# First experts in groups of 128 slots with resident second weights; in-degree counts in the attention loop

## The chip, the cores and the metric

The kernel runs on one core of a Trainium2 chip. The metric is the device time of one execution in microseconds (us); of several executions the median counts. On its engines: TensorE multiplies (PE, its weight loads are shown apart as PEld), VectorE is DVE, ScalarE is ACT, GpSimd is POOL, SyncE is SP and issues most transfers.

## What is computed

```python
x = x + gat(layernorm(x), edge_index)        # 6250 nodes x 256, 200000 edges, 8 heads
# top-2 of 8 experts, hidden width 512, gelu
xn = layernorm(x) * gamma + beta
w, idx = softmax(top_k(xn @ Wr + br, 2))
x = x + sum_e (gelu(xn @ W1[e] + b1[e]) @ W2[e] + b2[e]) * w_full[..., e]
x = x + gnn(layernorm(x), edge_index)        # 1/sqrt(in_deg), 1/sqrt(out_deg) on each edge
x = x + moe_top1(layernorm(x))               # 8 experts, hidden 1024, relu, capacity
```

`in_deg` of the third step is how often a node stands as a source in the edge list, plus one for its own loop.

## The kernel before, in words

The program is a row of blocks, each with its own instruction stream for every engine and a barrier behind it. All times of order inside a block are set by semaphores, and each engine's stream is in order.

**Edge lists and tables** (`edge_lists`, `edge_tables`) turn the edge list into block rows in DRAM. Among them are two lists of each edge's source, split as `hi = src // 128` and `lo = src % 128`, stored as `T.hi` and `T.lo`.

**The attention loop** (`gat_edges`, L1143) has 104 slots, each for 16 tiles of 128 edges. POOL issues 16 indirect gathers of 128 rows per slot (L1291), into a ring of four buffers. A gather into a buffer waits until the sums of the slot four before are done (semaphore `sc`). ACT builds one-hot matrices, DVE runs the chain of scans and exponents (`totals`, `carries`, `maxima`, `exponents`), multiplies the messages (L1421) and adds each window's sum (`add`, L1441); PE makes the sums (`scatter`, L1529) and the target terms (`dst_terms`, L1537), which wait for DVE's L1402.

**The rows stage** (`AttentionRows`, `rows_and_logits`) divides, adds, normalizes and makes the router's logits. Its SP queue also writes zeros over the whole of `y1`, the DRAM buffer that the experts' rows are later scattered to (`zero_fill`).

**Routing** (`route`, L2434) picks the two experts of each token, ranks the tokens of each expert, and builds the table of slots with 98 pairs of one-hots on DVE (L2597, L2598) and 98 products on PE. POOL has nothing to do in it.

**The first experts** (`experts`, L2639) take 56 groups of 256 slots; each expert's tokens are padded to whole groups. Per group: SP loads the expert's `W1`, `b1`, `W2`, `b2` by a register that holds the expert's number (two buffers); POOL gathers 2 x 128 rows of the normalized tokens (L2697) and scatters 2 x 128 result rows (L2704); PE turns the rows (L2729), makes the hidden product with a 128x128 piece of `W1` held and 256 slots streamed through it (L2739), and the output product with 128 slots' hidden values held and 256 columns of `W2` streamed (L2749). The piece of `W1` that is held takes every FC-th column (FC = 4), 16 bytes apart:

```python
last = pe.matmul(ph[:, f % 2, 0:tok], w1s[:, b, c, f:F:FC], xT[:, b, c, :],
                 start=c == 0, stop=c == 1)
```

An f32 product is run as two passes, each with its own weight load, so 8 products of a group show as 16 instructions. On PE the order is `hidden` of group t-1, `turn` of group t, `outs` of group t-1: the output product follows its own gelu with only the turn between.

Beside the experts, `DenseTables` (L693) runs two things for the third step, on the same engines: it gathers 62 sets of 128 part rows (L755, POOL), subtracts a code (L786, DVE), turns them on PE in f32 (L809) and stores them; and it counts sources: DVE compares 16 columns of `hi` and `lo` with an iota (L775, two comparisons of 128x2048 and 128x784 bf16), and PE sums the products of these one-hots (L798, 16 products of 49 columns per step, two steps per group), 112 steps in all.

## Time and profile before

| | |
|---|---|
| median of 3 runs | 5165.58 us (5165.16 to 5166.62) |
| the profiled execution's own time | 5160.36 us |
| its span | 5158.5 us |
| attention loop (first to last gather and its sums) | 193.5 to 2312.8 us |
| rows stage | 2312.8 to 2411.4 us |
| routing | 2411.4 to 2489.4 us |
| first experts | 2489.4 to about 3046 us |

The span is what the profiler saw of the profiled execution; the execution's own time is 1.9 us more. Busy times are per engine, so they say which engine is nearly full in a stage, while the waits and the timeline say which wait ends last.

### The profile page before, as it was taken

The numbers are of one execution on the slowest core, as the hardware profiler recorded it, in microseconds if no ns is written. First come the engines' busy times: TensorE is split into PE (matmuls) and PEld (weight loads), VectorE is DVE, ScalarE is ACT, GpSimd is POOL, SyncE is SP. The second block draws the span as 40 slices with busy tenths as digits, with TensorE's granted clock in tenths as the row PEclk, the third lists the DMA queues.
The fourth block names the chain that finished last, engine by engine and source line by source line (L and its number), as shares of the span: only waits on it lengthen the run. The fifth ranks groups of instructions, "written<-read, shape, count | busy, mean of one in ns | idle before, by whom it ended". The sixth has DMA issues, their size and how long they took to land. (4 is left out here: it accounts for less than half of the span.)

```text
span 5158.5 us, 87040 instructions
## 1 busy us (share of the span) xinstructions
PE 4148.6 (80%) x27330; PEld 3007.9 (58%) x27331; DVE 3458.9 (67%) x7608; ACT 1653.8 (32%) x2854; POOL 2326.2 (45%) x2329
## 2 busy tenths in 40 slices
PE   3477777777777777765899965699999999958998
PEld 2355555555555555545688853466665666657787
DVE  6366666656666665667655557899998999764444
ACT  1233333333333333323122236333333333231211
POOL 1377777777777777752466630000000000024553
PEclk9677777877777777775999986899999999958999
DMA  4766666666666666644466653454554545453432
GB/s 122 190 168 170 164 173 164 171 165 167 169 164 173 164 173 164 166 121 185 141 197 203 196 167 109 90 91 91 93 90 84 94 88 95 77 194 113 136 121 87
DMA packets 950329, 733.54 MB, mean 142 GB/s; under 512 B 706952, under 2 KB 835523, under 8 KB 948055
## 3 DMA queue, kind: packets, MB, share of 16 engines
q1 hardware_dynamic: 834187, 426.96, 32.3%
q0 software_dynamic: 109264, 296.24, 21.4%
q10 hardware_dynamic: 6652, 7.32, 0.5%
q8 instruction: 143, 2.34, 0.2%
q14 instruction: 83, 0.68, 0.0%
HBM read 485.13 MB, written 92.37 MB: 112 GB/s over the span
## 5 line engine op out<-in xcount | busy, mean ns | idle before, releaser
L1291 POOL DMA_INDIRECT gat_rows<-h_rows,gat_sources x1664 | 1579.1, 949 | 509.2 <-issue 485.2
L1529 PE MATMUL gat_sum_ps<-gat_rows,gat_onehot 128*128 128x265 f32 x3328 | 1171.3, 511 | 4.3 <-DVE gat_rows L1421 3.9
L1529 PEld LDWEIGHTS gat_sum_ps<-gat_rows,gat_onehot 128*128 128x128 f32 x3328 | 794.3, 251 | 192.3 <-issue 4.3
L2211 ACT CAST gnn_z<-build_ps 128x392 bf16<-128x392 f32 x992 | 479.7, 485 | 756.2 <-PE build_ps L2226 755.9
L2235 PE MATMUL back_ps<-zb_pieces,gnn_z 128*128 128x384 bf16 x3038 | 634.6, 325 | 0.0
L2257 PE MATMUL front_ps<-x_res_wide,front_rows 128*128 128x448 bf16 x2604 | 619.2, 352 | 0.0
L2152 DVE TENSOR_TENSOR onehot_low<-dense_codes,dense_iota_bf 128x2048 bf16<-128x2048 bf16 x496 | 602.9, 1216 | 1.8 <-PE build_ps L2226 1.7
L2131 POOL DMA_INDIRECT front_rows<-zf_piece_rows,vrow_nodes x62 | 58.8, 948 | 1154.8 <-PE front_ps L2257 1144.6
L1421 DVE TENSOR_TENSOR gat_rows<-gat_rows,gat_numerators_ps 128x1024 f32<-128x1024 f32 x416 | 502.0, 1207 | 0.0
L2226 PEld LDWEIGHTS build_ps<-onehot_high,onehot_low 128*128 128x128 bf16 x7936 | 352.8, 98 | 190.8 <-issue 44.2
L2739 PE MATMUL moe_hidden_ps<-moe_rows_T,moe_w 128*128 128x256 f32 (+1 forms) x1408 | 457.9, 481 | 3.2 <-DMA moe_b<-in_L_ffn_b 1.2
L1367 DVE TENSOR_TENSOR_SCAN gat_running<-gat_flags,gat_turned_ps 128x128 f32<-128x128 f32 x104 | 43.7, 420 | 608.8 <-PE gat_turned_ps L1502 608.8
L2749 PE MATMUL moe_out_ps<-moe_w,moe_hidden 128*128 128x256 f32 x1920 | 433.3, 383 | 12.3 <-ACT moe_hidden L2766 11.9
L1441 DVE TENSOR_TENSOR x_res_wide<-x_res_wide,gat_sum_ps 128x265 f32 x832 | 355.4, 427 | 94.9 <-DVE x_res_wide L1441 90.6
L2739 PEld LDWEIGHTS moe_hidden_ps<-moe_rows_T,moe_w 128*128 128x128 f32 x1408 | 378.0, 322 | 68.7 <-issue 9.2
L2226 PE MATMUL build_ps<-onehot_high,onehot_low 128*128 128x49 bf16 x7936 | 373.7, 188 | 49.5 <-DVE onehot_high L2152 41.6
L2749 PEld LDWEIGHTS moe_out_ps<-moe_w,moe_hidden 128*128 128x128 f32 x1920 | 358.8, 190 | 75.1 <-issue 25.3
L2766 ACT ACTIVATE moe_hidden<-moe_hidden_ps,moe_b 128x256 f32<-128x256 f32 (+1 forms) x352 | 194.1, 551 | 551.6 <-PE moe_hidden_ps L2739 551.6
L2235 PEld LDWEIGHTS back_ps<-zb_pieces,gnn_z 128*128 128x128 bf16 x3038 | 263.2, 97 | 150.7 <-issue 1.2
L2164 DVE TENSOR_TENSOR gnn_z<-gnn_z,front_ps 128x448 f32<-128x448 f32 x434 | 267.0, 615 | 82.9 <-PE front_ps L2257 81.6
L2257 PEld LDWEIGHTS front_ps<-x_res_wide,front_rows 128*128 128x128 bf16 x2604 | 223.1, 97 | 140.3 <-issue 1.2
L1309 ACT ACTIVATE gat_numerators_ps<-gat_exponents 128x128 f32<-128x128 f32 x104 | 29.3, 281 | 849.0 <-DVE gat_exponents L1414 642.0
(375 smaller groups left out, 5583.2 us busy)
## 6 DMA issues: line engine op xcount, KB each, us to landing
moe_w<-in_L_ffn_W SPq DMA_DIRECT2D x112, 512.0 KB
gat_targets<-gat_step_targets SPq DMA_DIRECT2D x104, 512.0 KB
moe_w<-in_L_ffn_w SPq DMA_DIRECT2D x32, 1024.0 KB
gat_rows<-h_rows,gat_sources POOLq DMA_INDIRECT x1664
gat_flags<-gat_tile_flags SPq DMA_DIRECT2D x104, 128.0 KB
normal_rows<-moe_xn_all SPq DMA_DIRECT2D x14, 896.0 KB, 5.6
mid_taken<-moe_rows_out SPq DMA_DIRECT2D x14, 896.0 KB, 7.4
moe_rows_out<-slot_zeros SPq DMA_DIRECT2D x24, 512.0 KB
```

What stands on the lines that cost most here:

```text
L1291: pool.indirect_dma_start(out=g[:, b, t, :], out_offset=None, in_=T.h[:, :], in_offset=bass.IndirectOffsetOnAxis(ap=idx[:, b, t:t + 1], ax ...
L1421: dve.tensor_tensor(rows[:, :, :, 0:HD], rows[:, :, :, 0:HD], pW[:, n * PART:(n + 1) * PART, :].unsqueeze(3).to_broadcast([P, PART, H, HD] ...
L1441: dve.tensor_tensor(window(w), window(w), po[:, s % BANKS, 0:W], ALU.add).then_inc(ad, 1)
L1529: last = pe.matmul(po[:, s % BANKS, 0:W], o[:, b, s * SUB + t, :], g[:, b, s * SUB + t, :], start=t == 0, stop=t == SUB - 1)
L2152: last = dve.tensor_tensor(out[:, n, :, :, :], ct[:, k % SLOTS, a, at].rearrange("p (u t) -> p u t", t=HITS).unsqueeze(2) .to_broadcast(sh ...
L2164: dve.tensor_tensor(yfT[:, at:at + CN], yfT[:, at:at + CN], pf[:, n, 0:CN], ALU.add).then_inc(ya, 1)
L2211: nc.scalar.copy(AT[:, k % 2, :, CHUNK * c:CHUNK * (c + 1)], pb[:, c % 2, 0:CHUNK * NT].rearrange("p (u h) -> p h u", u=CHUNK)).then_inc(a ...
L2226: last = pe.matmul(pb[:, c % 2, u * NT:(u + 1) * NT], ol[:, n, i, :, t], oj[:, n, i, :, t], start=True, stop=True)
L2235: ins = pe.matmul(py[:, (k - 1) % 2, 0:3 * P], AT[:, (k - 1) % 2, h, :], zb3[:, h, :, :].rearrange("p s f -> p (s f)"), start=h == 0, stop ...
L2257: ins = pe.matmul(pf[:, bank, 0:CN], zfv[:, first + s, m * P:(m + 1) * P], AV[:, first + s, chunk * CN:(chunk + 1) * CN], start=n == 0, st ...
L2739: last = pe.matmul(ph[:, f % 2, 0:tok], w1s[:, b, c, f:F:FC], xT[:, b, c, :], start=c == 0, stop=c == 1)
L2749: last = pe.matmul(py[:, q % 2, 0:D], hT[:, f, q * P:(q + 1) * P], w2s[:, b, f, :], start=f == 0, stop=f == FC - 1)
```

## The change

1. `TOK1` goes from 256 to 128, so there are 106 groups of 128 slots instead of 56 of 256.
2. A new function `resident_experts` replaces `experts` for the first expert layer. All eight `W2` and `b1` are loaded once, in the rows stage (`Resident.load`), all eight `b2` at its start. Only `W1` is loaded for each group. The output product of a group is made one group later (`outs` with lag 2), with its `W2` chosen by a register. The hidden product has a bank of its own for each of its four pieces.
3. The 62 part-row gathers move from the experts into routing, on POOL (`gather_parts`). In the experts the codes of the first 62 groups are cast to bf16 and turned in bf16.
4. The counts leave the experts. In the attention loop each of the 104 slots makes one step: two comparisons on DVE at the slot's start, 16 products on PE after the slot's fourth sum (`COUNT = 3`), one addition of 128x49 on DVE. `hi` and `lo` are now one DRAM tensor `T.halves` of 104 x 16 columns, filled up with a number that matches nothing. SP loads 16 columns per slot.
5. `y1` is no longer zeroed; only its 22 pad rows per choice are.

```diff
-TOK1 = 256
+TOK1 = 128
...
@@ gat_edges, SP, slot @@
                 if a >= RING:
+                    sp.wait_ge(co, n - (RING - 1) + 2)
+                    sp.nop(nofuse=True)
+                sp.dma_start(hl[:, b, :, :], T.halves[:, :, bass.ds(n * CH, CH)]).then_inc(cl[b], 16)
+                if a >= RING:
                     sp.wait_ge(ga[b], i * (16 * TILES))
@@ gat_edges, DVE @@
+            def count_onehots(j, i, a):
+                b = a % RING
+                dve.wait_ge(cl[b], i * 16 + 16)
+                if a:
+                    dve.wait_ge(sc, j * STEPS - (STEPS - COUNT - 1))
+                for out, half, w in ((ohl, 1, P), (ohh, 0, NT)):
+                    shape = [P, CH // 2, w, 2]
+                    last = dve.tensor_tensor(out[:, :, :, :],
+                                             hl[:, b, half, :].rearrange("p (u t) -> p u t", t=2).unsqueeze(2).to_broadcast(shape),
+                                             iob[:, 0:w, :].unsqueeze(1).to_broadcast(shape), ALU.is_equal)
+                last.then_inc(co, 1)
...
+                if s == COUNT:
+                    until(dve, cd, j)
+                    dve.tensor_tensor(C.in_deg[:, :], C.in_deg[:, :], po[:, s % BANKS, W:W + NT], ALU.add).then_inc(cd, 1)
                 dve.tensor_tensor(window(w), window(w), po[:, s % BANKS, 0:W], ALU.add).then_inc(ad, 1)
...
+                if now:
+                    count_onehots(n - 2, i - (1 if a % RING < 2 else 0), a - 2)
                 if chain:
                     totals(n - 1, i - (1 if a % RING == 0 else 0), a - 1)
@@ gat_edges, PE, scatter @@
+                if s == COUNT:
+                    pe.wait_ge(co, j + 3)
+                    for c in range(CH):
+                        last = pe.matmul(po[:, s % BANKS, W:W + NT], ohl[:, c // 2, :, c % 2], ohh[:, c // 2, :, c % 2],
+                                         start=c == 0, stop=c == CH - 1)
                 last.then_inc(sc, 1)
@@ AttentionRows.load @@
-        self.filled = zero_fill(sp, [self.y1[0:2 * self.S.ROWS, :], *self.more], self.zf, self.zs)
+        pads = self.S.ROWS - self.S.N
+        for a in range(2):
+            sp.dma_start(self.y1[a * self.S.ROWS + self.S.N:(a + 1) * self.S.ROWS, :], self.zf[0:pads, :]).then_inc(self.zs, 16)
+        self.filled = 32
+        self.weights.load(sp)
@@ route @@
+            @block.gpsimd
+            def _(pool):
+                gather_parts(pool, S, C, tables, k.parts, k.pg)
@@ resident_experts @@
+            def take(t):
+                if t >= 2:
+                    pool.wait_ge(tp, t - 1)
+                pool.indirect_dma_start(
+                    out=xr[:, t % 2, :], out_offset=None, in_=xn[:, :],
+                    in_offset=bass.IndirectOffsetOnAxis(ap=src_of[:, t:t + 1], axis=0)).then_inc(xl[t % 2], 16)
...
+            def hidden(i, b, t, first):
+                pe.wait_ge(tc, t + 1)
+                pe.wait_ge(wl[b], i * 16 + 16)
+                for f in range(FC):
+                    if not (first and b == 0):
+                        pe.wait_ge(hc, t * FC + (f + 1 - FC))
+                    for c in range(2):
+                        last = pe.matmul(ph[:, f, 0:P], w1s[:, b, c, f:F:FC], xT[:, b, c, :],
+                                         start=c == 0, stop=c == 1)
+                    last.then_inc(hp, 1)
+
+            def outs(i, b, t, first):
+                e = expert.at(2, b)
+                pe.wait_ge(hc, t * FC + FC)
+                if not first:
+                    pe.wait_ge(yc, t - 1)
+                for f in range(FC):
+                    last = pe.matmul(py[:, b, 0:D], hT[:, b, f, :], W.w2[:, bass.ds(e, 1), f, :].rearrange("p a d -> p (a d)"),
+                                     start=f == 0, stop=f == FC - 1)
+                last.then_inc(yp, 1)
+
+            pe.wait_ge(side.ir, 1)
+            pe.wait_ge(W.wl, W.full)
+            phased(pe, groups, [(1, None, hidden), (1, S.SUPER, side.turn(pe)), (0, None, turn), (2, None, outs)], 2, expert.fetch)
```

How the instructions stand on two engines at the places that matter. First DVE in the attention loop, around the end of one slot and the start of the next (`TENSOR_LOAD gat_windows` reads the slot's windows into registers). Before:

```order
L1441 ISA
L1441 TENSOR_TENSOR x_res_wide<-x_res_wide,gat_sum_ps 128x265
L1240 ISA
L1240 TENSOR_LOAD gat_windows
L1365 ISA
L1366 REGISTER_ALU
L1367 SCALAR_TENSOR_TENSOR gat_running<-gat_flags,gat_turned_ps 128x128
```

The same place of the changed kernel:

```order
L1410 TENSOR_TENSOR in_deg<-in_deg,gat_sum_ps 128x49
L1411 ISA
L1411 TENSOR_TENSOR x_res_wide<-x_res_wide,gat_sum_ps 128x265
L1188 ISA
L1188 TENSOR_LOAD gat_windows
L1322 ISA
L1325 TENSOR_TENSOR count_onehot_lo<-count_halves,count_iota 128x2048
L1325 TENSOR_TENSOR count_onehot_hi<-count_halves,count_iota 128x784
L1332 ISA
L1333 REGISTER_ALU
L1334 SCALAR_TENSOR_TENSOR gat_running<-gat_flags,gat_turned_ps 128x128
```

The two comparisons stand between the last addition of a slot and the first scan of the next, which waits for PE; the addition of the counts stands ahead of the slot's fourth window addition.

Then PE in the first experts, one group inside the loop. Before:

```order
L2739 MATMUL moe_hidden_ps<-moe_rows_T,moe_w 128x256 x4
L2737 REGISTER_ALU
L2739 MATMUL moe_hidden_ps<-moe_rows_T,moe_w 128x256 x2
L2737 REGISTER_ALU
L2739 MATMUL moe_hidden_ps<-moe_rows_T,moe_w 128x256 x2
L2726 ISA
L2729 MATMUL moe_turn_ps<-ident,moe_rows 128x128 x4
L2744 REGISTER_ALU
L2747 REGISTER_ALU
L2749 MATMUL moe_out_ps<-moe_w,moe_hidden 128x256 x8
L798 MATMUL source_counts_ps<-count_onehot_hi,count_onehot_lo 128x49 x32
```

One group of the changed kernel, of half as many slots:

```order
L2798 TENSOR_LOAD moe_group_expert
L2885 ISA
L2888 ISA
L2890 MATMUL moe_hidden_ps<-moe_rows_T,moe_w 128x128 x2
L2888 REGISTER_ALU
L2890 MATMUL moe_hidden_ps<-moe_rows_T,moe_w 128x128 x2
L2888 REGISTER_ALU
L2890 MATMUL moe_hidden_ps<-moe_rows_T,moe_w 128x128 x4
L771 MATMUL codes_ps<-codes_ident,part_codes 128x128 x2
L2876 ISA
L2880 MATMUL moe_turn_ps<-ident,moe_rows 128x128 x2
```

Behind the turn come four output products of 128x256, each with an instruction for its register address. So a group keeps its eight hidden products, while turns and output products are halved; the load of the expert numbers comes once in two groups.

## Rows read from the trace of the kernel before

**Rows 1.** Busy time by stage: attention loop, routing, first experts

```profile
core 0: us, PE busy (x) PEld busy (x) DVE busy (x) ACT busy (x) POOL busy (x), PEclk, DMA share, GB/s
193.50:2312.80 2119.30, 1562.06 (x6345) 1078.93 (x6345) 1306.22 (x3542) 704.70 (x729) 1579.14 (x1664) 0.78 0.63 165
...
2411.40:2489.40 78.00, 46.54 (x200) 32.51 (x200) 70.71 (x275) 1.52 (x2) 0.00 (x0) 0.74 0.00 1
2489.40:3046.00 556.60, 526.78 (x3932) 471.72 (x3932) 312.40 (x512) 130.47 (x287) 347.30 (x286) 0.98 0.61 195
```

**Rows 2.** Groups of instructions in the attention loop, 500 to 2000 us

```profile
L1291 POOL DMA_INDIRECT gat_rows<-h_rows,gat_sources x1198 | 1136.8, 949 | 364.9 <-issue 348.4 <-PE gat_sum_ps L1529 16.5
```

**Rows 3.** Waits, ten slots of that loop: us in total, times, longest us

```profile
DVE gat_running L1367 <- PE gat_turned_ps L1502: 58.0, 10, 6.2
...
POOL gat_rows L1291 <- issue: 46.6, 153, 0.3
...
PE gat_dst_terms_ps L1537 <- DVE gat_dst_terms L1402: 16.6, 10, 2.0
```

**Rows 4.** Timeline of one slot of that loop: start, length, instruction

```profile
1010.61 0.43 DVE L1409 SCALAR_TENSOR_TENSOR gat_sums<-gat_sums 128x264 f32<-128x264 f32 x1
1010.76 1.10 POOL L1291 DMA_INDIRECT gat_rows<-h_rows,gat_sources  x1 [0.30 <-issue]
...
1012.00 0.43 DVE L1441 TENSOR_TENSOR x_res_wide<-x_res_wide,gat_sum_ps 128x265 f32 x1 [0.21 <-DVE x_res_wide L1441]
1012.16 0.95 POOL L1291 DMA_INDIRECT gat_rows<-h_rows,gat_sources  x1 [0.30 <-issue]
```

**Rows 5.** Timeline in the first experts: two row stores beside the comparisons

```profile
2744.99 1.23 DVE L775 TENSOR_TENSOR count_onehot_lo<-count_lo,count_iota 128x2048 bf16<-128x2048 bf16 x1
...
2745.14 1.94 POOL L2704 DMA_INDIRECT moe_rows_out<-moe_out_rows,moe_slot_target  x1 [2.05 <-DVE moe_out_rows L2794]
...
2746.60 1.22 DVE L775 TENSOR_TENSOR count_onehot_lo<-count_lo,count_iota 128x2048 bf16<-128x2048 bf16 x1
...
2747.39 1.28 POOL L2704 DMA_INDIRECT moe_rows_out<-moe_out_rows,moe_slot_target  x1 [0.30 <-issue]
```

**Rows 6.** Timeline in the dense stage: a gather beside a tensor_scalar

```profile
3339.16 0.35 DVE L2170 TENSOR_SCALAR merge_onehot<-iota_wide,vrow_local 128x256 f32<-128x256 f32 x1 [0.84 <-PE back_ps L2235]
3339.18 0.95 POOL L2131 DMA_INDIRECT front_rows<-zf_piece_rows,vrow_nodes  x1 [0.30 <-issue]
```

**Rows 7.** Groups of instructions in the first experts, 54 groups of 256

```profile
L2739 PE MATMUL moe_hidden_ps<-moe_rows_T,moe_w 128*128 128x256 f32 x864 | 223.8, 413 | 1.2
L2739 PEld LDWEIGHTS moe_hidden_ps<-moe_rows_T,moe_w 128*128 128x128 f32 x864 | 210.1, 327 | 7.9 <-issue 7.0
L2749 PE MATMUL moe_out_ps<-moe_w,moe_hidden 128*128 128x256 f32 x865 | 201.0, 385 | 11.3 <-ACT moe_hidden L2766 11.2
...
L2749 PEld LDWEIGHTS moe_out_ps<-moe_w,moe_hidden 128*128 128x128 f32 x864 | 159.7, 190 | 43.5 <-issue 22.8 <-ACT moe_hidden L2766 1.2
...
L798 PE MATMUL source_counts_ps<-count_onehot_hi,count_onehot_lo 128*128 128x49 bf16 x1760 | 56.0, 187 | 0.0
```

**Rows 8.** Timeline of TensorE over one group of the first experts

```profile
2802.81 4.19 PE L2739 MATMUL moe_hidden_ps<-moe_rows_T,moe_w 128*128 128x256 f32 x16
...
2806.83 0.60 PE L2729 MATMUL moe_turn_ps<-ident,moe_rows 128*128 128x128 f32 x4
...
2807.63 3.72 PE L2749 MATMUL moe_out_ps<-moe_w,moe_hidden 128*128 128x256 f32 x16 [0.20 <-ACT moe_hidden L2766]
```

**Rows 9.** The first two weight loads of the hidden, then of the output product

```profile
2802.80 0.54 PEld L2739 LDWEIGHTS moe_hidden_ps<-moe_rows_T,moe_w 128*128 128x128 f32 x2 [0.27 <-issue]
...
2807.62 0.30 PEld L2749 LDWEIGHTS moe_out_ps<-moe_w,moe_hidden 128*128 128x128 f32 x2 [0.43 <-issue]
```

**Rows 10.** Timeline from the rows stage to routing

```profile
2410.95 0.17 ACT L1742 COPY moe_raw_logits<-moe_po 128x8 f32<-128x8 f32 x1 [1.06 <-PE moe_po L1772]
...
2411.43 0.57 DVE L2502 TENSOR_TENSOR moe_logits<-moe_raw_logits,b_router 128x392 f32<-128x392 f32 x1 [17.00 <-PEq L1662]
```

More of the change, by code:

```diff
@@ L116, in join, with staged @@
         self.eng.wait_ge(self.sem, self.n)
-class RoundTable:
-    def __init__(self, nc, engine, row, depth, lag, top):
-        self.nc, self.engine, self.row, self.depth, self.lag, self.top = nc, engine, row, depth, lag, top
-        self.at = {}
-    def fetch(self, i):
-        start = i * self.depth - self.lag
-        skip = -start if isinstance(start, int) and start < 0 else 0
-        n = self.depth - skip
-        _, values = self.nc.values_load_multi_w_load_instructions(
-            self.row[:, bass.ds(start + skip, n)], engines=(self.engine,), min_val=0, max_val=self.top,
-            skip_runtime_bounds_check_because="the table's rows were clamped to their range when they were built")
-        for j in range(n):
-            self.at[(skip + j - self.lag) % self.depth] = values[j]
-def staged(eng, steps, stages, depth, tables=()):
+def staged(eng, steps, stages, depth):
     def tick(i, j):
@@ L166, in staged, with phased, tick, turn @@
     with eng.Fori(2, rounds) as i:
-        fetch(i)
         for j in range(depth):
             tick(i, j)
-    if any(lag for lag, _ in stages):
+    for j in range(max(lag for lag, _ in stages)):
+        tick(rounds, j)
+def phased(eng, steps, stages, depth, fetch=None):
+    def tick(i, j):
+        for lag, limit, stage in stages:
+            slot = (j - lag) % depth
+            back = (lag - j + slot) // depth
+            t = i * depth + (j - lag)
+            if not isinstance(i, int):
+                if limit is None or limit > low:
+                    stage(i - back, slot, t, False)
+            elif 0 <= t < (steps if limit is None else limit):
+                stage(i - back, slot, t, i == back)
+    def turn(i):
+        if fetch is not None:
+            fetch(i)
+        for j in range(depth):
+            tick(i, j)
+    rounds = steps // depth
+    most = max(lag for lag, _, _ in stages)
+    limits = sorted({limit for _, limit, _ in stages if limit is not None and limit < steps})
+    assert steps % depth == 0 and most <= depth and all(limit % depth == 0 for limit in limits)
+    at = 0
+    for end in [limit // depth for limit in limits] + [rounds]:
+        turn(at)
+        turn(at + 1)
+        low = (at + 2) * depth - most
+        with eng.Fori(at + 2, end) as i:
+            turn(i)
+        at = end
+    if fetch is not None:
         fetch(rounds)
-    for j in range(max(lag for lag, _ in stages)):
+    for j in range(most):
         tick(rounds, j)
@@ L793, in compare @@
[L793 to L801 removed]
+            if not first:
+                dve.wait_ge(self.tp, t - 1)
@@ L2709, in _ @@
                     take(t)
-                if side is not None and 1 <= t <= groups:
-                    side.gather(pool, t - 1)
                 if t >= 2 and final is None:
@@ L2751, in outs @@
                     last.then_inc(yp, 1)
-            if side is None:
-                staged(pe, groups, [(1, hidden), (0, turn), (1, outs)], 2)
-            else:
-                staged(pe, groups, [(1, hidden), (0, turn), (1, outs), (1, side.turn(pe))], 2)
-                side.last(None, pe)
+            staged(pe, groups, [(1, hidden), (0, turn), (1, outs)], 2)
         @block.scalar
@@ L2766, in hidden @@
                     nc.scalar.activation(hT[:, f, :], ph[:, f % 2, 0:tok], func, bias=b1s[:, b, f:f + 1]).then_inc(hc, 1)
-            if side is None:
-                staged(act, groups, [(0, hidden)], 2)
-            else:
-                side.load(act)
-                staged(act, groups, [(1, side.copy(act)), (0, hidden)], 2)
+            staged(act, groups, [(0, hidden)], 2)
         @block.vector
@@ new lines, with __init__, fetch, at @@
+class Choice:
+    def __init__(self, nc, engine, table, top):
+        self.nc, self.engine, self.table, self.top = nc, engine, table, top
+    def fetch(self, i):
+        first = max(2 * i - 2, 0) if isinstance(i, int) else i * 2 - 2
+        n = min(2 * i + 2, self.table.shape[1]) - first if isinstance(i, int) else 4
+        _, self.values = self.nc.values_load_multi_w_load_instructions(
+            self.table[0:1, bass.ds(first, n)], engines=(self.engine,), min_val=0, max_val=self.top,
+            skip_runtime_bounds_check_because="the groups' experts were clamped to their range when they were written")
+        self.shift = 2 - (2 * i - first) if isinstance(i, int) else 0
+    def at(self, lag, slot):
+        back = -(-(lag - slot) // 2) if lag > slot else 0
+        return self.values[2 - 2 * back + slot - self.shift]
```

323 lines of the change are left out of this document (186 added, 137 removed).

## The prediction

> **What bounds the kernel now.** I read the stages first, because the change touches three of them and each has its own limit [rows 1]. In the attention loop no compute engine is full: PE is busy 1562 of 2119 us, DVE 1306, and POOL 1579. Yet POOL sets the pace. A gather takes 0.949 us [rows 2] and the next starts 0.30 us behind it, with "issue" as the reason and nothing else [rows 3]; 1198 gathers in 1500 us are one per 1.252 us, and 16 of them are 20.0 us, against 2119.3 / 104 = 20.4 us for a slot with the loop's head and tail. The reader is to see that POOL never waits for longer than its own 0.3 us, while the others do: DVE stands still 58.0 / 10 = 5.8 us per slot ahead of its first scan, PE 1.7 us for L1402 [rows 3]. Whatever lengthens a gather lengthens the loop; what DVE or PE do more is free up to these gaps.
>
> In the first experts PE is the limit: busy 526.8 of 556.6 us at a granted clock of 0.98 [rows 1], which is the 2.4 GHz level. 522.5 us hold 54 groups [rows 7], 9.68 us each: hidden 3.80 us (first load at 2802.80, the next phase's first load about 2806.60), turn with its gap about 1.0 us to 2807.63, output 3.5 us, counts about 1.04 us and codes about 0.3 us [rows 8, 9]. In routing POOL does nothing for 78.0 us [rows 1].
>
> **The hidden product in groups of 128.** This is the largest term. Hidden and output passes stream the same width, 256 columns of f32, and differ in what they hold: a hidden pass takes 223.8 / 864 = 0.259 us of busy time, an output pass 201.0 / 865 = 0.232, and a weight load reads 327 ns against 190 [rows 7]. The held piece of W1 is read with 16 bytes between columns, the hidden values without a gap. The first two loads of a phase, when nothing streams yet, tell the load by itself: two loads last 0.54 us for W1, so the second starts 0.54 - 0.33 = 0.21 us after the first; for the output it is 0.30 - 0.19 = 0.11 us [rows 9]. In the stream the sixteen passes take 3.80 / 16 = 0.237 us each. So a hidden pass is set by its load. Halving the streamed columns does not shorten it, and the change keeps the stride. A group of 128 slots then costs the same 3.8 us as one of 256 did: 106 x 3.80 = 403 us against 56 x 3.80 = 213, **+190 us**. Bounds: if only the lone load counts, 16 x 0.21 = 3.4 us and 106 x 3.4 = 360, +147; above, the 3.80 with another 0.1 us, +200.
>
> The Trainium skill says otherwise ("TensorE: Matmul & The Clock Gate", LDWEIGHTS): a load takes the held columns divided by 1.2, 107 ns for 128, and it names no stride. The load behind the output product agrees with that (0.11 us), the one of W1 does not. By that rule the hidden passes would cost about as much as before for the whole layer; this is a rival below.
>
> **The rest of that stage.** Output: 8 passes per group instead of 16, 3.56 to 1.78 us, 106 x 1.78 - 56 x 3.56 = -11. Turns halve with the slots: 0. Counts leave: 112 steps, -57 (56.0 for 110 steps [rows 7]). Codes in bf16: two f32 turns per set took about 0.2 us, I take half of 62 x 0.2 and their gaps, -12. The output product now comes a group after its gelu, so its wait goes: PEld stood 43.5 us before L2749, about half of it for ACT or the switch [rows 7], -22. Each group brings fixed gaps at its phase changes, 0.3 us by what the pieces leave of 9.68: 50 more groups, +15. Sum: 190 - 11 - 57 - 12 - 22 + 15 = **+103 us**. What is late next? DVE, ACT and POOL were busy 312, 130 and 347 of 557 us [rows 1], and lose the counts' work; loading W2 per group no longer happens, but PE never waited for weights there (hidden's idle time is 1.2 us in 54 groups [rows 7]), so that saves nothing. The load of W1 has two groups' time. The table loads on PE, one in two groups, I take as hidden behind queued output passes; bare, at the size of two such gaps each (my estimate), they would be 53 x 0.6 = +32. Range of the stage: +60 to +137.
>
> **Counts in the attention loop.** PE: 16 products of 49 columns, about 0.5 to 1.0 us per slot, stand just ahead of `dst_terms`, where PE waits 1.66 us for DVE [rows 3]: nothing, and if that cover were gone, still no gather waits for PE. DVE: comparisons of about 1.2 and 0.56 us and an addition of about 0.2, in front of the 5.8 us wait [rows 3]: nothing on DVE itself. SP: one small load and one wait more; the lists of sources are fetched slots ahead.
>
> But the comparisons have two inputs in SBUF, and such an operation holds up POOL. In the experts a row store beside this very comparison takes 1.94 us where the comparison ends 1.08 us after the store's start, and 1.28 us where it ends 0.43 us after [rows 5]. In the loop itself a gather beside L1409, two inputs in SBUF too, takes 1.10 instead of 0.95 us where L1409 ends 0.28 us after its start [rows 4]. In all three the excess (0.99, 0.33, 0.15) is the rest of the DVE operation less 0.1 us. So a gather that is about 0.1 us old when such an operation runs waits for its end; later it is not touched. Gathers reach that point every 1.25 us. A comparison of 1.22 us catches one nearly always, for 0.61 us in the mean: 1.22 x 1.22 / (2 x 1.25) = 0.60. The second one follows at once and mostly finds POOL past its point, +0.02. Placing it in rows 4: the last addition ends at 1012.43, the window load and the new addition put the comparison at about 1012.9 to 1014.1, and the gather due at 1013.41 waits about 0.6. Per loop 104 x 0.62 = **+65 us**. Bounds: 0 if gathers with this shape slip through, 104 x (1.2 + 0.5) = +177 if both catch one each time.
>
> The Trainium skill ("SBUF — State Buffer", Who interferes with whom) has both sides: a `tensor_tensor` with two SBUF inputs contends with a GpSimd instruction that reads SBUF, yet it infers that descriptor generation, which needs writes, is not stopped by it. By the second the loop's term would be 0. The three rows above speak for the first.
>
> **The rest.** Routing: 62 gathers at 1.25 us are 77.7 us on an idle POOL in a block of 78.0 us [rows 1], so the block now ends with POOL. Its DVE work has some operations with two SBUF inputs: +3. A `tensor_scalar` beside a gather costs it nothing (0.95 us [rows 6]), and routing's 196 pair operations are of that kind; were it otherwise, +10. Rows stage: the zeroing was not waited for, routing starts 0.3 us after ACT's last copy [rows 10]: 0. Setup and one more transfer ahead of the first source list: +1. Dense stage and second experts are unchanged.
>
> Sum: 103 + 65 + 3 + 1 = **+172 us**. The profiled execution took 5160.36 us; the median of the runs is 5.2 above it, so I forecast 5165.6 + 172, about 5338 us.
>
> **The rivals.** (a) The gathers are not held up: 5165.6 + 107 = 5273 us. For it speaks the mean of 0.949 us in a loop full of DVE work, against it rows 4 and 5. (b) The stalls and PE's gaps are at their upper ends: 137 in the experts, 104 x 1.06 = 110 in the loop, where each slot waits nearly a whole comparison, 15 for the rest, about 5428. For it speaks that DVE's start is tied to POOL's by a fixed chain, so a bad phase would repeat in each slot. (c) The other side: a load of W1 takes 0.11 us and a hidden pass shrinks with its columns. Then a group's hidden part is 16 x 0.11 = 1.8 us, 106 x 1.8 = 191, -22 instead of +190, and the stage comes to -109; with the loop's +65 the kernel takes about 5126 us, and 5061 if (a) holds too. It decides as soon as a hidden pass is below about 0.13 us. Against it stand rows 7 and 9. (d) The change does not do what it says about weights: holding W2 on chip helps only where loads are waited for, and none are, so no gain comes from there in any case. (e) Lone loads at 0.21 us and free gathers together: 5165.6 + 60 + 4 = 5230.
>
> **How the numbers follow.** Main forecast 0.66 (own range 5280 to 5400), (a) 0.12, (b) 0.12, (c) 0.05, (e) 0.05. The range takes in the main case, (a), most of (b) and is cut above (e): 5250 to 5430. A measurement can tell about 0.2% (10 us) from no change. Faster 0.05, same 0.02, slower 0.93.
>
> **What would show it.** Right: the hidden passes stay near 0.24 us with loads near 320 ns while they stream 128 columns; the first experts last about 660 us; gathers in the attention loop have a tail of one per slot at 1.2 to 2.1 us and the mean rises from 949 to about 988 ns; slots take about 20.7 us; POOL fills routing. Wrong: hidden passes near 0.11 us, a slot still at 20.0 us, or PE waiting for W1, for rows or for a table load in the experts.

## The result and the profile after

The changed kernel takes 5262.84 us (median of 4 runs, 5261.0 to 5265.98), the kernel before 5166.1 beside it (4 runs, 5165.16 to 5166.79): a ratio of 1.0188, 95% interval 1.017 to 1.0206. It is slower by 97 us where I forecast 172, inside the range (5250 to 5430). The profiled execution of the changed kernel took 5265.98 us (span 5264.2), that of the kernel before has a span of 5158.5; the spans differ by 105.7 us. The table sets the two traces side by side, cut at the first gather of the attention loop, its last sum, the last routing operation on DVE, the first turn of the experts and the first transfer behind them.

| stretch | before, us | after, us | difference | forecast |
|---|---|---|---|---|
| up to the first gather | 193.5 | 196.7 | +3 | +1 |
| attention loop | 2118.7 | 2163.2 | +44.5 | +65 |
| loop's end to routing | 99.2 | 99.3 | 0 | 0 |
| routing to the first turn | 86.9 | 91.9 | +5 | +3 |
| first experts | 552.9 | 613.7 | +60.8 | +103 |
| the rest | 2107.3 | 2099.4 | -8 | 0 |

Busy time by stage of the changed kernel, which answers to [rows 1]: the loop, routing up to its last DVE operation, the way to the first turn, the first experts.

```profile
core 0: us, PE busy (x) PEld busy (x) DVE busy (x) ACT busy (x) POOL busy (x), PEclk, DMA share, GB/s
196.70:2359.90 2163.20, 1649.91 (x8009) 1186.27 (x8009) 1496.01 (x3853) 704.75 (x729) 1624.86 (x1664) 0.76 0.61 162
2459.20:2538.70 79.50, 46.20 (x200) 33.35 (x200) 72.43 (x275) 1.47 (x2) 60.40 (x61) 0.71 0.31 100
2538.70:2551.10 12.40, 0.00 (x0) 0.00 (x0) 0.23 (x1) 0.00 (x0) 2.85 (x3) 0.50 0.47 152
2551.10:3164.80 613.70, 599.71 (x2880) 578.59 (x2880) 143.02 (x442) 173.36 (x487) 204.85 (x210) 0.98 0.42 142
```

PE in the experts is now busy for 599.7 of 613.7 us, with DVE, ACT and POOL at a third of it or less: DVE lost the comparisons (312 to 143 us) and nothing came of it, as the stage was PE's before and is PE's now. The clock stands at 0.98 in both, the 2.4 GHz level.

The groups of instructions of that stage, which answer to [rows 7]; the whole stage, 106 groups of 128.

```profile
L2890 PEld LDWEIGHTS moe_hidden_ps<-moe_rows_T,moe_w 128*128 128x128 f32 x1696 | 403.8, 328 | 5.2 <-DVE moe_rows_T L2932 2.5
L2890 PE MATMUL moe_hidden_ps<-moe_rows_T,moe_w 128*128 128x128 f32 x1696 | 402.2, 391 | 1.7 <-DVE moe_rows_T L2932 1.7
L2900 PE MATMUL moe_out_ps<-moe_w,moe_hidden 128*128 x848 | 200.4, 379 | 0.0
```

A hidden pass takes 402.2 / 1696 = 0.237 us of busy time with 128 streamed columns, against 0.259 with 256 [rows 7], and a load reads 328 ns as before. The 8% are gaps inside and behind the old phase: within a phase the loads follow each other every 0.233 us in both traces, so half the columns bought nothing. An output pass still streams 256 columns and takes 200.4 / 848 = 0.236, as it did.

One group on TensorE's two queues, answering to [rows 8, 9]:

```profile
2700.65 3.81 PEld L2890 LDWEIGHTS moe_hidden_ps<-moe_rows_T,moe_w 128*128 128x128 f32 x16
...
2704.26 0.33 PEld L771 LDWEIGHTS codes_ps<-codes_ident,part_codes 128*128 128x128 bf16 x2
...
2704.55 0.20 PEld L2880 LDWEIGHTS moe_turn_ps<-ident,moe_rows 128*128 128x128 f32 x2
...
2704.72 1.60 PEld L2900 LDWEIGHTS moe_out_ps<-moe_w,moe_hidden 128*128 128x128 f32 x8
...
2704.79 0.37 ACT L2918 ACTIVATE moe_hidden<-moe_hidden_ps,moe_b 128x128 f32<-128x128 f32 x1 [0.57 <-PE moe_hidden_ps L2890]
...
2706.34 3.81 PEld L2890 LDWEIGHTS moe_hidden_ps<-moe_rows_T,moe_w 128*128 128x128 f32 x16
```

The starts of the loads part the group: hidden 3.61 us, codes and turn 0.46, output 1.62, 5.69 in all. No row of TensorE has idle time in brackets: the seams that [rows 8] showed between phases are gone. The last gelu (ACT, 2704.79 to 2705.16) ends after the output product of the group before has begun, and nothing waits for it.

The attention loop, 500 to 2000 us: the gather's group, which answers to [rows 2], and the longer of the two comparisons.

```profile
L1243 POOL DMA_INDIRECT gat_rows<-h_rows,gat_sources x1173 | 1144.6, 976 | 357.6 <-issue 336.5 <-PE gat_sum_ps L1501 21.0
...
L1325 DVE TENSOR_TENSOR count_onehot_lo<-count_halves,count_iota 128x2048 bf16<-128x2048 bf16 x74 | 90.7, 1225 | 46.3 <-PE gat_sum_ps L1501 46.3
...
```

The gather's mean rose from 949 to 976 ns; 1664 x 0.0275 = 45.7 us is the loop's whole difference (44.5). Two places in the timeline of that loop show how: one gather runs into the comparison, another is past the point.

```profile
1118.24 0.95 POOL L1243 DMA_INDIRECT gat_rows<-h_rows,gat_sources  x1 [0.31 <-issue]
1118.41 1.23 DVE L1325 TENSOR_TENSOR count_onehot_lo<-count_halves,count_iota 128x2048 bf16<-128x2048 bf16 x1 [0.43 <-PE gat_sum_ps L1501]
...
1507.91 1.22 DVE L1325 TENSOR_TENSOR count_onehot_lo<-count_halves,count_iota 128x2048 bf16<-128x2048 bf16 x1 [0.99 <-PE gat_sum_ps L1501]
1508.22 1.73 POOL L1243 DMA_INDIRECT gat_rows<-h_rows,gat_sources  x1 [0.30 <-issue]
```

At 1508.22 the comparison ends 0.91 us after the gather's start and the gather is 0.78 longer than its 0.95: the rest, counted from 0.13 us after its start. At 1118.24 the comparison starts 0.17 us after the gather, and the gather keeps its 0.95.

### The profile page after: what moved, and what is told of

Read it like the earlier page. It is cut to its first block and busy times, and to the rows that moved or that the text cites. A ratio compares the mean times of both kernels' runs of the same rounds, so it can differ in the third digit from the quotient of the medians.

```text
span 5264.2 us, 90934 instructions
## 1 busy us (share of the span) xinstructions
PE 4308.8 (82%) x27942; PEld 3223.0 (61%) x27943; DVE 3483.5 (66%) x7853; ACT 1698.7 (32%) x3055; POOL 2292.7 (44%) x2318
## 5 line engine op out<-in xcount | busy, mean ns | idle before, releaser
L1243 POOL DMA_INDIRECT gat_rows<-h_rows,gat_sources x1664 | 1624.9, 976 | 510.3 <-issue 479.8
L1501 PE MATMUL gat_sum_ps<-gat_rows,gat_onehot 128*128 128x265 f32 x3328 | 1261.0, 542 | 4.0 <-DVE gat_rows L1388 3.6
L1501 PEld LDWEIGHTS gat_sum_ps<-gat_rows,gat_onehot 128*128 128x128 f32 x3328 | 859.8, 272 | 218.8 <-DVE gat_rows L1388 4.8
L2890 PEld LDWEIGHTS moe_hidden_ps<-moe_rows_T,moe_w 128*128 128x128 f32 x1696 | 403.8, 328 | 5.2 <-DVE moe_rows_T L2932 2.5
L2890 PE MATMUL moe_hidden_ps<-moe_rows_T,moe_w 128*128 128x128 f32 x1696 | 402.2, 391 | 1.7 <-DVE moe_rows_T L2932 1.7
L1474 PE MATMUL gat_turned_ps<-ident,gat_src_terms 128*128 128x128 f32 x104 | 49.1, 473 | 321.0 <-ACT gat_src_terms L1255 321.0
L2932 DVE TENSOR_SCALAR moe_rows_T<-moe_turn_ps,gamma,beta 128x128 f32<-128x128 f32 x212 | 77.3, 406 | 337.4 <-PE moe_turn_ps L2880 337.4
L2918 ACT ACTIVATE moe_hidden<-moe_hidden_ps,moe_b 128x128 f32<-128x128 f32 x424 | 155.8, 368 | 422.1 <-PE moe_hidden_ps L2890 422.1
```

Of the source, the lines that this page charges most:

```text
L1243: pool.indirect_dma_start(out=g[:, b, t, :], out_offset=None, in_=T.h[:, :], in_offset=bass.IndirectOffsetOnAxis(ap=idx[:, b, t:t + 1], ax ...
L1501: last = pe.matmul(po[:, s % BANKS, 0:W], o[:, b, s * SUB + t, :], g[:, b, s * SUB + t, :], start=t == 0, stop=t == SUB - 1)
L2890: last = pe.matmul(ph[:, f, 0:P], w1s[:, b, c, f:F:FC], xT[:, b, c, :], start=c == 0, stop=c == 1)
```

## Experiments

All ran with the kernel before beside them, which took 5159.6 us beside the first eight and 5166 to 5168 beside the last five. So I compare ratios, and stages of the traces.

**W1 in a row.** A held piece of W1 takes 128 adjacent columns instead of every fourth; W2 and b1 are laid out to fit.

```
-   w1s[:, b, c, f:F:FC]
+   w1s[:, b, c, f * P:(f + 1) * P]
...
-   w2[e].rearrange("(p c) d -> p c d", p=P)
+   w2[e].rearrange("(c p) d -> p c d", p=P)
-   b1.rearrange("e (p c) -> p e c", p=P)
+   b1.rearrange("e (c p) -> p e c", p=P)
```

> Theory (a hidden pass is set by the load of its held piece of W1, whose columns lie 16 bytes apart): with the piece's 128 columns side by side a lone load takes about 0.11 us, as that of the output product does, so 16 hidden passes of 128 columns fall from 3.61 us to 16 x 0.108 = 1.7 us, a group from 5.69 to 3.8 us, the first experts from 614 to 415 to 440 us, and the kernel from 5263 to about 5075 us (5060 to 5100 if rows or weights come late now and then). Rival 1 (128 columns of f32 cost about 0.23 us whatever the layout): hidden passes stay at 0.23 us, 5263. Rival 2 (TensorE gets quick enough that another engine or the load of W1, 512 KB per group, sets the pace): passes fall, but a group takes 4.5 to 5.5 us with TensorE waiting for weights or rows, 5140 to 5240.

Measured: 5074.38 us, ratio 0.9834 (0.9818 to 0.985). The experts went from 613.7 to 425.6 us, and a group from 5.69 to 3.85. The hidden product's groups and three phases:

```profile
L2890 PE MATMUL moe_hidden_ps<-moe_rows_T,moe_w 128*128 128x128 f32 x1696 | 211.5, 279 | 2.1 <-DVE moe_rows_T L2932 1.7
L2890 PEld LDWEIGHTS moe_hidden_ps<-moe_rows_T,moe_w 128*128 128x128 f32 x1696 | 208.0, 194 | 13.1 <-issue 5.9 <-DVE moe_rows_T L2932 2.5
```

```profile
2702.63 1.97 PEld L2890 LDWEIGHTS moe_hidden_ps<-moe_rows_T,moe_w 128*128 128x128 f32 x16
2704.52 0.21 PEld L771 LDWEIGHTS codes_ps<-codes_ident,part_codes 128*128 128x128 bf16 x2
2704.69 0.20 PEld L2880 LDWEIGHTS moe_turn_ps<-ident,moe_rows 128*128 128x128 f32 x2
```

The load fell from 328 to 194 ns, that of the output product, and a pass to 1.89 / 16 = 0.118 us. Little else became late: most groups take 3.85 us with codes and 3.74 without, a few 0.4 us more. The stride alone held the hidden product at 3.61 us; rivals 1 and 2 are out.

**The same in the kernel before**, with 256 columns, only in the first experts (W2 and b1 again to fit):

```
-   w1s[:, b, c, f:F:FC]
+   w1s[:, b, c, f * P:(f + 1) * P]
```

> The kernel before, groups of 256, with W1's pieces side by side. Theory (the load of W1 at 0.21 us lone was already just above what 256 streamed columns need): the 16 hidden passes fall from 0.237 to the output's 0.216 us each, 864 x 0.021 = 18 us, the kernel 5148 us. Rival (the pass of 256 columns was set by its columns and the stride cost nothing there): 5166, no difference. If the load and not the stream's width had set it and another 0.1 us could be had: below 5120, which I think excluded by the output's passes.

Measured: 5136.4 us, ratio 0.9955 (0.9938 to 0.9971), 23 us faster; the stage 552.9 to 531.3.

```profile
L2739 PE MATMUL moe_hidden_ps<-moe_rows_T,moe_w 128*128 128x256 f32 x896 | 211.3, 390 | 1.8 <-DVE moe_rows_T L2783 0.7
```

A pass is now 211.3 / 896 = 0.236 us, the output's. At 256 columns the stride costs 0.023 us a pass, at 128 it costs 0.23 - 0.12 = 0.11. So the verdict on the change hangs on W1's layout: with it in a row on both sides the change is 5136.4 to 5074.4, a gain of 62 us, in place of a loss of 97.

**The output product one group later** instead of two, on PE and DVE:

```
-   (0, None, turn), (2, None, outs)], 2, expert.fetch)
+   (0, None, turn), (1, None, outs)], 2, expert.fetch)
...
-   e = expert.at(2, b)
+   e = expert.values[2 - b - expert.shift]
```

> In the changed kernel the output product (on TensorE and its addition on VectorE) comes one group after the turn instead of two, as it stood before; all else stays. Theory (the two steps between are what closes TensorE's gaps): the last gelu of a group ends about 0.9 us after the last load of its hidden product, and the codes and the turn fill only 0.46 us (0.17 where there are no codes, in 44 groups), so the output product waits about 0.5 us with and 0.75 us without them: 62 x 0.5 + 44 x 0.75 = 64 us, the first experts 614 to about 675 us, the kernel about 5320 us on the scale of 5263 for the changed one. Rival (the queued loads hide the gelu as well, so that the later place is worth nothing): 5263.

Measured: 5343.71 us, ratio 1.0357 (1.034 to 1.0375); the stage 693.4 us, +79.8 where I expected +64. A group takes 6.25 us, every fourth 6.94.

```profile
2708.11 0.20 PEld L2880 LDWEIGHTS moe_turn_ps<-ident,moe_rows 128*128 128x128 f32 x2
2708.85 1.16 PEld L2900 LDWEIGHTS moe_out_ps<-moe_w,moe_hidden 128*128 128x128 f32 x6 [0.54 <-issue]
```

The output's first load starts 0.74 us behind the turn's instead of 0.17, behind the gelu that ends at 2708.72. So moving the output product one group further is worth 80 us to the changed kernel. Why each fourth group takes 0.7 us more I did not trace.

**No comparisons in the loop:**

```
-   last = dve.tensor_tensor(out[:, :, :, :], ..., ALU.is_equal)
+   last = dve.tensor_copy(ohl[:, 0, 0, :], hl[:, b, 1, 0:2])
```

> The comparisons for the counts are left out of the attention loop (a copy of two elements takes their place, the products of zeros stay, so the source counts are wrong); the loads, the 16 products and the addition stay. Theory (the loop lengthened by 44.5 us because a comparison holds up a gather): the gather's mean returns from 976 to 949 to 952 ns, the loop by 42 to 45 us, the kernel to about 5219 us. Rival (the products on TensorE, the load or the wait of the addition lengthen it): gathers stay at 976 ns or the loop stays at 2163 us, 5263.

Measured: 5216.81 us, ratio 1.0108 (1.0092 to 1.0125).

```profile
L1243 POOL DMA_INDIRECT gat_rows<-h_rows,gat_sources x1199 | 1135.8, 947 | 365.2 <-issue 357.0 <-PE gat_sum_ps L1499 8.2
```

The gathers are back at 947 ns and the loop at 2114.7 us, 48.5 less. The comparisons are the loop's whole cost: without them it is as short as in the kernel before (2118.7).

**One product of 16:**

```
-   for c in range(CH):
+   for c in range(1):
```

> Of the 16 products that add up a block's source counts only the first is made (the source counts are wrong); the comparisons and the addition stay. Theory (TensorE has slack in the attention loop, only the comparisons cost time there): the gathers' mean stays near 976 ns and the kernel at 5263 (5255 to 5266). Rival (the products push the destination terms later and with them the comparisons or the release of a ring slot): the loop gets shorter by more than 10 us.

Measured: 5265.31 us, ratio 1.0207 (1.019 to 1.0224), against 1.0188 for the change; the loop 2161.1 us, the gathers 975 ns. The products are free, as argued.

**Comparisons in four pieces each:**

```
+   for u in range(0, CH // 2, 2):
+       shape = [P, 2, w, 2]
        last = dve.tensor_tensor(out[:, u:u + 2, :, :], ..., ALU.is_equal)
```

> Each comparison is cut into four over a quarter of the rows, the same work in pieces of about 0.36 and 0.2 us. Theory (a gather that comes to its point while such an operation runs waits for the end of that one operation): it waits for the rest of a piece only, 0.1 to 0.2 us per slot instead of 0.43, so the gather's mean falls from 976 to 955 to 962 ns, the loop's extra from 44 to 10 to 20 us, and the kernel takes 5230 to 5240 us. Rival (what counts is the time that such work takes in total, or the next piece catches the gather again): the mean stays at 976 ns or rises a little, 5260 to 5275.

Measured: 5248.59 us, ratio 1.017 (1.0154 to 1.0187); the loop 2149.5 us, 13.7 less, the gathers 967 ns: between theory and rival. One slot:

```profile
1006.39 1.43 DVE L1326 TENSOR_TENSOR count_onehot_lo<-count_halves,count_iota 128x512 bf16<-128x512 bf16 x4 [0.99 <-PE gat_sum_ps L1502]
1006.52 1.11 POOL L1243 DMA_INDIRECT gat_rows<-h_rows,gat_sources  x1 [0.30 <-issue]
1007.73 0.77 DVE L1326 TENSOR_TENSOR count_onehot_hi<-count_halves,count_iota 128x196 bf16<-128x196 bf16 x4
1007.93 1.05 POOL L1243 DMA_INDIRECT gat_rows<-h_rows,gat_sources  x1 [0.30 <-issue]
```

Each gather is let go when the piece that it met ends (0.16 and 0.10 us). But the eight pieces last 2.1 us together, so two gathers of a slot meet one, and in most slots both are held: the 0.4 us of before became 0.3. The gathers that meet a piece are 19 us longer in all, 0.18 per slot, which is what the theory said. The other part came from elsewhere: gathers that meet no piece are 16 us longer, where it is 6 in the kernel before and in the changed one, because gathers and VectorE now meet at other phases and the loop's own operations on SBUF hold more of them. Here it is a scan:

```profile
1202.11 0.48 DVE L1365 TENSOR_TENSOR_SCAN gat_running<-gat_flags,gat_carries,gat_running 128x128 f32<-128x128 f32 x1
1202.25 1.10 POOL L1243 DMA_INDIRECT gat_rows<-h_rows,gat_sources  x1 [0.30 <-issue]
```

The mechanism stood; I had counted one catch and no change of phase.

**A comparison with a constant**, so that one input lies in SBUF, not two:

```
-   last = dve.tensor_tensor(out, data, iob[...].to_broadcast(shape), ALU.is_equal)
+   last = dve.tensor_scalar(out, data, 0.0, None, ALU.is_equal)
```

> The comparison is made with a constant instead of the table: the same shapes and output, one input in SBUF instead of two (the one-hot rows and so the source counts are wrong). Theory: an operation with one input in SBUF holds no gather, 948 to 952 ns, 5219 us, whatever its duration. Rival (every 16-bit operation on SBUF data holds a gather for its rest): the mean falls only as far as the operation gets shorter; at equal length it stays at 976 ns.

Measured: 5234.64 us, ratio 1.0144 (1.0127 to 1.0161); gathers 958 ns.

```profile
1001.58 0.69 DVE L1325 TENSOR_SCALAR count_onehot_lo<-count_halves 128x2048 bf16<-128x2048 bf16 x1 [0.99 <-PE gat_sum_ps L1501]
1001.67 1.42 POOL L1243 DMA_INDIRECT gat_rows<-h_rows,gat_sources  x1 [0.30 <-issue]
```

The operation ends 0.60 us after the gather's start, less 0.13 is 0.47, and the gather is 0.47 longer. My theory fell: one input holds a gather too. The gain is that the operation is shorter (0.73 us, not 1.22). The rival as I put it, any 16-bit operation, was left.

**The same with an input that repeats one element:**

```
+   hl[:, b, half, :].unsqueeze(2).to_broadcast([P, CH, w])
```

> The comparison with a constant again, but with an input that repeats one element instead of two side by side (the same count of elements and output size, wrong counts), so that VectorE should take it at one element per cycle: I expect about 2.2 and 0.9 us instead of 0.73 and 0.37. Theory A (a VectorE operation holds a gather when it reads and writes 16-bit data in its fast form, or has two inputs in SBUF; neither holds here): gathers at 948 to 952 ns in spite of the longer operation, the loop back at about 2117 us, 5215 us. Theory B (every operation on 16-bit data in SBUF holds a gather for its rest): the operation of 2.2 us catches one or two gathers of each slot for 1 us and more, the mean is above 1010 ns, 5330 us and more.

Measured: 5290.43 us, ratio 1.0241 (1.0224 to 1.0258); the operations take 1.27 and 0.56 us, not the 2.2 and 0.9 that I wanted, so this is no test of a slow form. Gathers 990 ns. It holds longer than the real comparison of the same length, and this place tells why:

```profile
1063.21 1.80 POOL L1243 DMA_INDIRECT gat_rows<-h_rows,gat_sources  x1 [0.30 <-issue]
1063.66 1.23 DVE L1324 TENSOR_SCALAR count_onehot_lo<-count_halves 128x2048 bf16<-128x2048 bf16 x1 [0.51 <-PE gat_sum_ps L1500]
```

It starts 0.45 us after the gather, when the real comparison did no harm, ends at 1.68, and the gather is 0.85 longer: held from a second point at 0.83 us. That holds for all 26 gathers of the loop whose operation started 0.15 to 0.48 us after them. Those whose operation started 0.52 us after them or later were not held; there the operation itself took up to 0.24 us longer and ended some 1.99 us after the gather's start, so it seems to be VectorE that waited.

**32 bits, one input**, 1024 elements, in place of both comparisons:

```
+   last = dve.tensor_scalar(wide, low[:, :].unsqueeze(2).to_broadcast([P, CH // 2, P]), 0.0, None, ALU.is_equal)
```

> In place of the two comparisons stands one operation with a constant on 1024 elements, 32 bits in and out, one input in SBUF (the counts come out as zero; the products, loads and the addition stay). I expect it to last about 1.1 us, nearly as long as the longer comparison. Theory (32-bit operations with one input in SBUF hold no gather, as the front's rows showed; what holds them is 16-bit data or a second input in SBUF): the mean of a gather is 948 to 955 ns, the loop about 2117 us, 1.010 times the kernel before. Rival (any VectorE operation on SBUF data of that length holds a gather): 0.3 to 0.5 us per slot, a mean of 970 to 980 ns, 1.018 times.

Measured: 5235.56 us (2 runs), ratio 1.0131 (1.0113 to 1.015). The operation took 0.75 us, the gathers 958 ns.

```profile
1022.39 1.19 POOL L1244 DMA_INDIRECT gat_rows<-h_rows,gat_sources  x1 [0.30 <-issue]
1022.76 0.69 DVE L1326 TENSOR_SCALAR count_wide<-count_low 128x1024 f32<-128x1024 f32 x1 [0.43 <-PE gat_sum_ps L1502]
...
1183.76 0.69 DVE L1326 TENSOR_SCALAR count_wide<-count_low 128x1024 f32<-128x1024 f32 x1 [0.44 <-PE gat_sum_ps L1502]
1183.84 1.43 POOL L1244 DMA_INDIRECT gat_rows<-h_rows,gat_sources  x1 [0.30 <-issue]
```

Both points again: 1.06 - 0.83 = 0.23 (0.24 measured) and 0.61 - 0.13 = 0.48 (0.48). The theory fell and the rival is borne out for this operation, though it took 0.75 us, not the 1.1 that I had expected: neither 16 bits nor a second input is needed.

**The changed kernel again**, as a measure for the last runs:

> The changed kernel itself beside the others, so that they can be set against it on one chip: 1.0188 times the kernel before, 5252 to 5262 us where that takes 5160.

Measured: 5262.55 us, ratio 1.0184 (1.0167 to 1.0201), experts 613.6 us, loop 2161.5.

**W1 in a row and eight pieces:** the loop over `u` in steps of 1, `shape = [P, 1, w, 2]`.

> Both remedies: W1's pieces side by side and each comparison in eight pieces of about 0.25 and 0.15 us. Theory: the experts as in the run with W1 alone (426 us), and of each slot's two gathers that meet pieces each is held for the rest of one, about 0.08 us, so the gathers' mean is 956 to 962 ns and the loop 22 to 30 us shorter than in the changed kernel: 5074 - 25 = 5049 us where the kernel before takes 5160 (5040 to 5060). Rival (pieces that follow without a gap catch a gather again and again): no better than four pieces, 5060 or more.

Measured: 5091.07 us, ratio 0.985 (0.9834 to 0.9867); the experts as expected (426.2 us), the gathers at 982 ns, the loop at 2175.8, worse than whole comparisons.

```profile
1024.05 1.87 POOL L1243 DMA_INDIRECT gat_rows<-h_rows,gat_sources  x1 [0.30 <-issue]
1024.05 1.04 DVE L1326 TENSOR_TENSOR count_onehot_hi<-count_halves,count_iota 128x98 bf16<-128x98 bf16 x8
```

Here the gather is held over all eight pieces of the second comparison, 0.92 us: they start 0.12 us apart and last 0.2 each, and between them it does not get in. The pieces of the run before, 0.17 and 0.34 us apart, let it go. The rival was right, for short pieces.

**W1 in a row and four pieces:** the two edits above together.

> W1's pieces side by side, and each comparison in four pieces of the sizes that took 13.7 us off the loop. Both act in different stages, so they add: 0.9834 of the kernel before with W1 alone, less 14 of 5160 us, that is 0.981 (0.9795 to 0.982), 5068 us where the kernel before takes 5166. Rival (the loop's part depends on the phase in which slots fall, as with eight pieces): between 0.983 and 0.985.

Measured: 5068.24 us (5 runs), ratio 0.9805 (0.9792 to 0.9819), as the theory had it. Busy time of its loop and its first experts:

```profile
199.60:2350.00 2150.40, 1614.28 (x8009) 1130.38 (x8009) 1538.71 (x4477) 704.72 (x729) 1610.72 (x1664) 0.76 0.62 163
2541.40:2967.40 426.00, 411.64 (x2880) 382.99 (x2880) 142.78 (x442) 173.25 (x488) 204.48 (x210) 0.98 0.63 204
```

This version beats both kernels: 2% below the one before, some 3.7% below the changed one.

## Why the prediction was right, and where its sizes were off

**The number.** 5263 us lies in the range, but below the main case's own range (5280 to 5400), and nearest to rival (a), 5273, whose mechanism is refuted: the gathers are held. The two mechanisms of the main case are shown; each of its large terms was too high, and the range held because it reached down to (a), so the hit owes something to luck. In the sums below, a stage's time is counted on TensorE's queue from each weight load to the next and added up by phase.

**The hidden product (+190).** The mechanism is shown: the strided load sets the pass, and both runs with W1 in a row prove it from either side. The size was 23 us too high. I took 3.80 us per group, the distance between two phases in [rows 8, 9]; in it lay two seams of 0.1 us, one at the ninth load and one behind the last, that the changed kernel does not have. It is 3.61 now, and over the stage 215.6 us became 382.6: +167. Rival (c), 0.11 us per load, was wrong for this kernel and right for the one with W1 in a row (0.118). The rule of the Trainium skill ("TensorE: Matmul & The Clock Gate", LDWEIGHTS) fits the adjacent columns, 0.118 against its 0.107 us, and not the strided ones.

**The output product (-11).** 187.3 us became 171.9: -15. By its loads the old phase was 3.34 us and not 3.56, the new one is 1.62.

**Turn, codes and gaps (-12 - 22 + 15 = -19).** In the changed kernel it takes 0.46 us a group with codes (62 groups) and 0.34 without (44, whose period is 5.57 us); over the stage 83.4 us became 46.4: -37. Some 6 us of it I had not seen: one early group of the kernel before turns seven sets of codes instead of one, 0.96 us apart. The +15 for 50 more sets of gaps is the step that failed here. The gaps were waits for a gelu just made, not a fixed price of a change of phase, and a second group of distance takes them away; the run with one group of distance puts them back, at 80 us. The 0.3 us did not follow from its own rows either: the pieces named (3.80, 1.0, 3.5, 1.04, 0.3) leave 0.04 of 9.68. Nor does the stage's upper bound of 137 come out of its terms, which give 103 + 10 + 32 = 145. The counts' -57 stood (-59.5). The terms come to +167 - 15 - 37 - 60 = +55, and 6 us more lie behind the last load: 61. The table loads on PE (one in two groups) left no trace, as assumed.

**The attention loop (+65).** The mechanism was right in what it had to do: a comparison holds the gather that is 0.13 us old, for its rest, and nothing else in the counts costs time (no comparisons, one product). Over the whole loop a comparison ran when 104 gathers were that old. It held 83 of them, to its end less 0.12 to 0.13 us, and had started at least 0.07 us before each; the other 21 started before it or less than 0.05 us behind it and were not held by it. The size failed at "0.61 us in the mean", which takes the two engines' phases as unrelated. They are tied, as rival (b) said, but to a pattern of four slots: the waits at 1093 to 1181 us are about 0.78, 0.02, 0.30 and 0.34 us, and 0.4 is the loop's mean.

**The reason behind it** was too narrow. I wrote "an operation with two inputs in SBUF" and that a `tensor_scalar` costs nothing. Three runs refute that. The Trainium skill ("SBUF - State Buffer", Who interferes with whom) names the other half: an operation with one input in SBUF that runs in a two-port mode contends too, and takes the shared read and write interface. The runs fit this with one correction, though no row tells an operation's mode. An operation with two inputs, which takes the read interface alone, held gathers at 0.13 us and not at 0.83; one-input operations did so at both. The same section of the Trainium skill infers that descriptor generation is not stopped by a `tensor_tensor`; here it is. That 0.13 us is where a gather reads and 0.83 where it writes is my reading, no run shows it. [Rows 6] misled me by their phase. That operation started less than 0.03 us before its gather, which was too late to hold it, as for 27 others of its line; the one that started 0.13 us before held its gather for 0.09:

```profile
4456.36 0.35 DVE L2170 TENSOR_SCALAR merge_onehot<-iota_wide,vrow_local 128x256 f32<-128x256 f32 x1 [0.73 <-PE back_ps L2235]
4456.49 1.04 POOL L2131 DMA_INDIRECT front_rows<-zf_piece_rows,vrow_nodes  x1 [0.30 <-issue]
```

A comparison with its table in PSUM was to be the direct test of the second input; it gave no time, as no bank was free. The trace before bears on it all the same: 347 gathers came to that point while the multiplication of the messages ran, 1.2 us long, with one input in SBUF and one in PSUM, and none was held.

```profile
1002.81 1.19 DVE L1421 TENSOR_TENSOR gat_rows<-gat_rows,gat_numerators_ps 128x1024 f32<-128x1024 f32 x1
1003.15 0.94 POOL L1291 DMA_INDIRECT gat_rows<-h_rows,gat_sources  x1 [0.30 <-issue]
```

**Routing (+3, measured +5).** This is where the same matter shows outside the loop. Routing's operations on DVE, after and then before:

```profile
L718 POOL DMA_INDIRECT unit_part_rows<-gnn_part_rows,vrow_part x62 | 61.4, 990 | 49.4 <-SPq L2435 30.8 <-issue 18.6
...
L2579 DVE TENSOR_SCALAR moe_onehot_tile<-iota,moe_slot_tile,moe_token_number 128x106 f32<-128x106 f32 x98 | 33.5, 342 | 0.0
...
L2578 DVE TENSOR_SCALAR moe_onehot_lane<-iota,moe_slot_lane 128x128 f32<-128x128 f32 x98 | 27.4, 280 | 0.0
```

```profile
L2598 DVE TENSOR_SCALAR moe_onehot_tile<-iota,moe_slot_tile,moe_token_number 128x112 f32<-128x112 f32 x98 | 31.5, 321 | 0.0
...
L2597 DVE TENSOR_SCALAR moe_onehot_lane<-iota,moe_slot_lane 128x128 f32<-128x128 f32 x98 | 26.4, 269 | 0.0
```

Beside 62 gathers these operations are longer by 21 and 11 ns, and the gathers by 40: the block takes 2 us more. The other 3 us lie between it and the first turn (9.4 to 12.4 us), which has a new wait: PE needs the codes' identity, and DVE writes that only when the biases have been loaded.

```profile
2550.55 0.23 DVE L741 CAST codes_ident<-ident 128x128 bf16<-128x128 f32 x1 [11.88 <-DMA moe_b<-in_L_ffn_b]
2551.14 0.29 PEld L2880 LDWEIGHTS moe_turn_ps<-ident,moe_rows 128*128 128x128 f32 x2 [15.44 <-DVE codes_ident L741]
```

I had put routing's price on its few operations with two inputs and excluded the 196 pairs: the total came near for another reason. That block does not end with POOL either.

**The rest (0, measured -8).** In the dense stage the kernel before stops TensorE once for 5.7 us, with no wait that the profile shows:

```profile
3880.70 0.24 PE L2226 MATMUL build_ps<-onehot_high,onehot_low 128*128 128x49 bf16 x2 [5.72 <-issue]
```

Both traces of that kernel's kind have it (5.7 and 6.5 us, at the same place in the stage), some 6 us behind a first stop of 2.2 and 1.9 us. The twelve of the changed kind have the first alone (1.8 to 2.4 us). The dense code was not touched; what stops TensorE, and why the second stop is gone, is open.

## What to carry to other kernels

Before tiles are made narrower, look whether a pass is set by what it streams or by what it holds: the load's duration with nothing beside it told it here (0.21 against 0.11 us [rows 9]), and the held piece with 16 bytes between columns cost twice the adjacent one. Halving the stream then buys nothing, and laying the piece in a row comes first. Where DVE work is moved beside a queue of indirect transfers that sets the pace, its price is the rest of the operation that each transfer meets, so ask for the phase at which they meet. Cutting the work helped only with pieces that left room between them, and each cut moves the phases of everything else.

## What I had not expected of the hardware

- A gather is held by an operation with one input in SBUF, of 16 or of 32 bits, at 0.13 us and again at 0.83 us after its start; by one with two inputs only at 0.13. With one of two inputs in PSUM none of 347 was.
- Who starts first counts. At the first point an operation (whole, not cut in pieces) held only gathers that started at least 0.05 us behind it with one input, 0.07 with two, and none that started less than 0.045 us behind it or before it.
- Pieces that start 0.12 us apart hold a gather as one (0.92 us over eight pieces); pieces 0.17 us apart or more nearly always let it go.
- The load of 128 x 128 f32 takes 328 ns in the records with 16 bytes between columns and 194 without, and sets a pass at 0.23 and 0.12 us.
